# Order of TensorE's blocks at the end of each pair in the second of two attention layers

**Profiler page.** One profiled execution on the slowest core, in us unless ns is written; L12 is line 12 of the kernel. 1 busy time (PEld: TensorE's weight loads), 2 busy tenths in 40 slices (PEclk: granted clock), 3 DMA queues, 4 the chain that ended last, 5 costly groups with the idle time before them and its releaser, 6 DMA issues.

```text
span 924.6 us, 20158 instructions
## 1 busy us (share of the span) xinstructions
PE 881.2 (95%) x6773; PEld 764.1 (83%) x6774; DVE 513.5 (56%) x1257; ACT 511.7 (55%) x1450; POOL 374.0 (40%) x530
## 2 busy tenths in 40 slices
PE   6989999999999999999999987999999999999996
PEld 4567777777777779999999986899999999987653
DVE  4534434444445764434434447877777776666466
ACT  4576777777775244443343462655655555552565
POOL 3173444444443234455454551534434443443000
PEclk9999999999999799999999998999999999999998
DMA  9000000420002466777777813000000000000002
GB/s 267 1 1 2 1 1 2 146 72 1 0 2 80 138 240 234 244 245 258 232 262 246 252 61 89 25 23 13 12 23 11 12 1 2 1 1 0 1 1 91
DMA packets 36673, 76.18 MB, mean 82 GB/s; under 512 B 4941, under 2 KB 22721, under 8 KB 36481
## 3 DMA queue, kind: packets, MB, share of 16 engines
q1 hardware_dynamic: 32865, 65.11, 21.6%
q0 software_dynamic: 3744, 10.23, 3.3%
HBM read 66.02 MB, written 9.31 MB: 81 GB/s over the span
## 4 chain that ended last, share of the span: by engine, by line
PE 88%; DVE 4%; DMA 3%; issue 2%; ACT 1%; POOL 1%; SPq 0%; DVEq 0%; POOLq 0%
PE banks L1542 14%; PE banks L546 14%; PE banks L548 13%; PE banks L547 13%; PE banks L584 8%; PE banks L595 7%; PE banks L574 5%; PE banks L444 3%; PE banks L1827 2%; PE banks L515 1%; PE banks L1838 1%; PE banks L1832 1%; PE banks L1820 1%; PE banks L1532 1%; DMA region_a<-in_L_ffn_b 1%
## 5 line engine op out<-in xcount | busy, mean ns | idle before, releaser
L1098 ACT ACTIVATE region_a<-banks,negmax 128x154 f32<-128x154 f32 (+1 forms) x384 | 161.7, 434 | 29.3 <-DVE negmax L890 26.6
L1542 PE MATMUL banks<-region_b,region_a 128*128 128x128 f32 x1248 | 146.7, 276 | 1.5 <-ACT region_b L1578 1.4
L1542 PEld LDWEIGHTS banks<-region_b,region_a 128*128 128x128 f32 x1248 | 142.7, 192 | 3.2 <-ACT region_b L1578 1.7
L1242 POOL TENSOR_TENSOR region_a<-region_a,recip 128x640 f32<-128x640 f32 x64 | 80.3, 1255 | 137.4 <-DVE recip L894 137.4
L1205 POOL TENSOR_TENSOR region_a<-region_a,recip 128x512 f32<-128x512 f32 x64 | 66.7, 1042 | 134.3 <-DVE recip L894 94.9
L890 DVE TENSOR_REDUCE negmax<-banks 128x4 f32<-128x616 f32 (+1 forms) x128 | 100.5, 785 | 26.9 <-PE banks L574 14.2
L1633 DVE SCALAR_TENSOR_TENSOR region_b<-banks,region_a,region_b 128x128 f32<-128x128 f32 x156 | 43.9, 343 | 106.7 <-PE banks L1542 99.6
L584 PE MATMUL banks<-ident,region_a 128*128 128x128 f32 x640 | 95.0, 279 | 3.2 <-DVE pT_low L901 1.6
L584 PEld LDWEIGHTS banks<-ident,region_a 128*128 128x128 f32 x640 | 72.5, 141 | 16.6 <-issue 11.6
L546 PE MATMUL banks<-xT_high,Wq_high 128*128 128x256 f32 x256 | 77.8, 304 | 4.1 <-DVE xT_low L882 2.1
L1080 ACT CAST pT_high<-banks 128x640 fp32r<-128x640 f32 x64 | 44.4, 694 | 64.9 <-PE banks L584 64.9
(11 more groups left out here) (293 smaller groups left out, 2344.5 us busy)
## 6 DMA issues: line engine op xcount, KB each, us to landing
region_a<-in_L_ffn_W SPq DMA_DIRECT2D x39, 1024.0 KB
W<-in_L_ffn_W SPq DMA_DIRECT2D x1, 4096.0 KB, 17.9
W<-y_rows SPq DMA_DIRECT2D x16, 256.0 KB, 2.8
out<-x SPq DMA_DIRECT2D x8, 256.0 KB, 2.2
x<-in_x SPq DMA_DIRECT2D x1, 1536.0 KB, 13.1
region_b<-in_L_xattn_Wq SPq DMA_DIRECT2D x1, 1024.0 KB, 8.7
region_b<-in_L_xattn_Wo SPq DMA_DIRECT2D x1, 1024.0 KB, 13.6
xn_rows<-region_b SPq DMA_DIRECT2D x1, 1024.0 KB, 4.4
```

The lines of the kernel that those rows point to most:

```text
L1098: e = act.activation(into, source, ACT.Exp, bias=negmax[:, n % 2, u:u + 1], accum_out=sums[:, n % 2, u:u + 1])
L1242: pool.tensor_tensor(probs1[:, n % 2], probs1[:, n % 2], rc, ALU.mult).then_inc(sem("p_norm"), 1)
L1542: mm = pe.matmul(banks[:, 2 * r + part, m * P:(m + 1) * P], W1[r][:, k, cols], xgT[:, r, k, :], start=(k == 0), stop=(k == DK - 1))
```

**Starting point.**

| what | value |
|---|---|
| median of 3 runs | 925.53 us (922.88 to 928.38) |
| the profiled execution | 926.4 us, span 924.6 us |
| TensorE busy, PE | 881.2 us (95%) |
| VectorE busy, DVE | 513.5 us (56%) |
| ScalarE busy, ACT | 511.7 us (55%) |
| GpSimd busy, POOL | 374.0 us (40%) |
| share of PE in the chain that ended last | 88% |

**Task.**

```python
sim = jnp.einsum('hid,hjd->hij', qh, kh) * SCALE
mean = jnp.mean(sim, axis=-1, keepdims=True)
sim = (sim - mean) * ATTN_MATRIX_SCALE + mean
attn = jax.nn.softmax(sim, axis=-1)
out = jnp.einsum('hij,hjd->hid', attn, vh)
...
x = x + jnp.tanh(g_xattn[1]) * _L1_xattn_ref(_layernorm(x, axis=-1), ctx_768, ...)
```

**Change tried.** For the second layer alone. The transposes of the next pair's rows go from ahead of the step-6 scores to behind them. The step-6 values go from behind the query products of group 0 to ahead of them; the step-7 values go from the end of the step to ahead of the step-7 scores. VectorE and ScalarE copy the transposed rows in step 6 instead of step 5: ScalarE as the first thing of that step, VectorE behind the reciprocals and the maxima. The first layer keeps its order.

```diff
--- before.py
+++ after.py
@@ -726,34 +726,47 @@
                 if not first:
                     pe_pair_out(pe, L, 1, misc_ps, range(4, NC), 4 * i)
                 values(5)
-                if not last:
+                if not last and L is L0:
+                    if first:
+                        pe.wait_ge(sem("q2_sb"), 4)
+                    else:
+                        pe.wait_ge(sem("y_done"), 2 * i)
+                    pe.wait_ge(sem("xn_ready"), 2 * i + 4)
+                    pe_pair_x(pe, L)
+
+                next_scores(6)
+                if not last and L is L1:
                     if first:
                         pe.wait_ge(sem("q2_sb"), g0 + 4)
                     else:
                         pe.wait_ge(sem("y_done"), t0 + 2 * i)
                     pe.wait_ge(sem("xn_ready"), t0 + 2 * i + 4)
                     pe_pair_x(pe, L)
-
-                next_scores(6)
                 transposes(6)
                 if last and L is L0:
                     pe.wait_ge(sem("y_done"), t0 + 2 * i)
                     pe_rows(pe, 0)
+                if L is L1:
+                    values(6)
                 if not last:
                     pe.wait_ge(sem("xt2_sb"), x0 + i + 2)
                     pe_pair_q(pe, L, 0)
-                values(6)
+                if L is L0:
+                    values(6)
 
                 transposes(7)
                 if last and L is L0:
                     pe.wait_ge(sem("wr_in"), 48)
                     pe_logits(pe, 0)
                     pe_rows(pe, 1)
+                if L is L1:
+                    values(7)
                 next_scores(7)
                 if not last:
                     pe.wait_ge(sem("q2_sb"), g0 + 4 * i + 5)
                     pe_pair_q(pe, L, 1)
-                values(7)
+                if L is L0:
+                    values(7)
 
             pair_bodies(pe, L, emit)
             b = L.bodies[-1][-1]
@@ -978,6 +991,8 @@
                         reciprocals(n, s)
                         if not (last and n == 7):
                             row_max((n + 1) % 8, s + 1)
+                    if L is L1 and n == 6 and not last:
+                        pair_x_rest(i + 2)
                     if not (first and n == 0):
                         probsT_rest((n - 1) % 8, s - 1)
                     if g < 2 and mixing:
@@ -1009,7 +1024,7 @@
                             aggregate(dve, m, "in", NT, m == NT - 1)
                     if n in (3, 5) and not first:
                         add_y(dve, L, 2 * i + n // 2 - 3, n // 2 - 1, misc_ps[:, 0:D])
-                    if n == 5 and not last:
+                    if L is L0 and n == 5 and not last:
                         pair_x_rest(i + 2)
                     if n > 5 and not last and L is L1:
                         pair_q_rest(4 * i + n - 1, n - 6)
@@ -1145,13 +1160,15 @@
             def emit(i, first, last, before=None, batch=None, after=None):
                 for n in range(8):
                     s = 8 * i + n
+                    if L is L1 and n == 6 and not last:
+                        x_high(i + 2)
                     if not (first and n == 0):
                         probsT_high((n - 1) % 8, s - 1)
                     if not (last and n == 7) and not (first and n == 0 and L is L0):
                         exponentials((n + 1) % 8, s + 1)
                     if n < 2:
                         pair_q_high(4 * i + n + 3, n + 2)
-                    if n == 5 and not last:
+                    if L is L0 and n == 5 and not last:
                         x_high(i + 2)
                     if n > 5 and not last:
                         pair_q_high(4 * i + n - 1, n - 6)
```

**Effect.** Slower: a run takes 1.1% more time than it did.

The changed kernel takes 936.05 us (median of 6, 935.24 to 941.13) against 925.82 us (median of 6) of the kernel before: ratio 1.0111, 95% interval 1.0085 to 1.0136, so about 10.2 us slower. The profiled execution took 935.99 us, with a span of 934.2 us, 9.6 more than before.

The account below looks back on a forecast made before the run. TensorE was taken as the bound where the change acts. Seven pairs at 2.3 us less 4.2 us made 11.9 us slower, with later slack perhaps returning a little: 936.5 us, 930.5 to 940.5 holding it 8 times in 10.

Parts of the forecast that it names:

- the order in which both engines take their copies: Second layer: both engines copy the value bank after the query copies; the contrary case would leave only 4.2 us saved, 921 us.
- The seventh values wait about 1.7 us for the second copy of their bank: At a pair's end, seventh values overwrite the sixth values' bank; TensorE has only five transposes meanwhile and stands about 1.7 us.
- The third query products of a pair lose 0.6 us more: Next pair's first step: TensorE's work between scores and third query products shrinks from 3.80 to 2.73 us, losing about 0.6 us.
- The wait ahead of the row transposes goes: Ahead of the next pair's row transposes: six score products cover a wait of 0.7 us, six times, 4.2 us less.
- Later slack may take back a little: After the sum of 11.9 us slower: later slack may recover a little of the loss; no size given.

**Why the prediction was right, and where one of its steps was not.**

The change makes the kernel 10.2 us slower (ratio 1.0111, 1.0085 to 1.0136), 936.05 us; 936.5 was forecast. The main cause is a wait of TensorE ahead of the seventh value products at the end of each of seven pairs: they overwrite a PSUM bank that VectorE empties only after it has copied the query products. TensorE starts them 2.25 us after a block of transposes that takes 0.52 us, a loss of 1.73 us. When ScalarE and VectorE took those copies in the other order, with TensorE's program as changed, the kernel took 925.93 us, level with the kernel before (ratio 0.9997, 0.9977 to 1.0018), and the seventh value products started 0.70 us behind those transposes.

The forecast rested on the order in which both engines take their copies, read from the program, and the trace bears it out. The last sixth value product ended at 759.95, so ScalarE could have copied that bank from then on; it stood idle for 0.82 us, copied the query products at 761.43, and that bank only behind them, at 761.91. The Trainium skill, page "PSUM — Partial Sum Buffer", section "Engine vs sequencer instructions", states that the queues of ScalarE and VectorE are strictly first in, first out. The trace agrees for ScalarE, by this idle time of 0.82 us; VectorE's two copies followed in the same order, at 762.05 and 762.65.

By the steps of the forecast:

- *The seventh values wait about 1.7 us for the second copy of their bank.* Right: 1.73 us in each of seven pairs, 12.1 us. The forecast added up 2.23 us from where the query products give way to the end of the second copy: 0.85 to the start of VectorE's copy of the query products, then 0.69 for each of the two copies. Measured were 2.25: 0.82, then 0.60 from the start of one copy to that of the next, 0.68 for the second, and 0.15 until TensorE started. The copies kept their durations; that they overlap by 0.09 and the 0.15 at the end were not in the sum, and nearly cancel.
- *The third query products of a pair lose 0.6 us more, since the seventh values no longer stand ahead of them.* Right: 0.68 us, 4.8 us in all, and with the same 3.35 us from the scores' end (765.46) to the end of VectorE's copy of the query products (768.81). With the seventh values alone put back behind the query products, the third ones started 0.46 us behind their transposes, as before the change.
- *The wait ahead of the row transposes goes, six times 0.7 us, 4.2 us.* The total held by two errors that cancel. The wait occurs five times, not six: the five between 600 and 840 us are all, since the pair's end that lies ahead of that window is the first pair's. It comes from VectorE reaching late the sum that empties the bank of the pair's second output tile (`L847`; both output tiles go through the bank of the transposed rows, `misc_ps`), and in the seventh pair VectorE has no mixing work (`L833`, adding gathered rows to a later tile of `x`) to do ahead of it. The timeline of VectorE in the kernel before, ahead of the sixth and of the seventh pair's row transposes:

```profile
749.90 0.83 DVE L833 SCALAR_TENSOR_TENSOR x<-W,weight,x 128x256 f32<-128x256 f32 x1
750.66 0.41 DVE L789 BATCH_NORM_STATS2 loop_stats<-x 128x6 f32<-128x256 f32 x1
751.00 0.46 DVE L847 SCALAR_TENSOR_TENSOR x<-banks,gates,x_biased 128x256 f32<-128x256 f32 x1
...
782.53 0.42 DVE L789 BATCH_NORM_STATS2 loop_stats<-x 128x6 f32<-128x256 f32 x1
782.87 0.47 DVE L847 SCALAR_TENSOR_TENSOR x<-banks,gates,x_biased 128x256 f32<-128x256 f32 x1
```

  At 749.90 an `L833` (0.83 us) stands ahead of the statistics and of `L847`, which releases the transposes; at 782.53 it doesn't, and the row transposes at 783.39 follow the values without idle time. And each wait costs 0.80 to 0.88 us, not 0.7, counted from block to block: here the value products ahead of it reach 1.85 us (749.67 to 751.52) where they take 1.05 undisturbed. The five together are 4.2 us.
- *Later slack may take back a little.* The forecast stayed about 1 us under its sum (925.5 and 11.9 is 937.4); the slack was 1.75 us: the query products of group 0 had waited for the low part of the rows, which made 0.72 us of the block ahead of them (752.85 to 753.57). With the sixth values in between it is 0.47 us (758.15 to 758.62), seven times.

12.1 and 4.8 less 4.2 and 1.75 is 10.95 us; the stretch from the first pair's value products of step 5 to the first value products behind the last pair measured 11.04 us longer (240.52 against 229.48). That 936.5 lies within half a microsecond of the measured 936.05 is partly luck: the two new waits came to 0.8 us more than the 16.1 forecast and the slack to 0.8 us more than allowed, and the count and the size of the old wait missed in opposite directions.

One thing the forecast did not see, and which does not change its sum: the moved sixth values had filled a second dependency. The scores of the next pair's first step need the query products that were just made. With the sixth values ahead of these and the seventh values behind the scores, the scores wait instead, 0.85 us in each of seven pairs: that kernel took 928.59 us (ratio 1.0027, 0.9997 to 1.0057) where I expected 920. In the changed kernel the longer wait and the seventh values cover this one: the copy is over at 762.74, and the scores start at 764.62.

A rival explanation is that the copies of the transposed rows, moved into the same step, hold up the rest of ScalarE's and VectorE's work. It fell: with the row transposes and these copies moved alone the kernel took 928.28 us (ratio 1.0018, 0.9998 to 1.0038), and with the values moved alone 941.45 us (ratio 1.0182, 1.0143 to 1.0222).

**What to carry to other kernels.**

When blocks of the bounding engine are reordered, list for each block what it reads and what it overwrites, and follow each to its releaser in the fixed order of the copying engines: a block that is moved ahead of a producer leaves a hole behind that producer, and a block that reuses a bank waits for every copy that stands in the queue ahead of its own. Move the copies along with the blocks: here two exchanged copies were worth 10 us, while the reordering without them lost as much. Even with them the reordering gained nothing clear of the noise (ratio 0.9997), since the wait of the third query products, 0.66 to 0.68 us in each of seven pairs, stayed. Count how often a wait occurs from its rows and look at why one instance lacks it, rather than multiply by the loop's count.

**What the runs showed that I had not expected.**

A wait of TensorE costs more than the idle time that the profile shows beside it: 1.73 us from block to block against 1.55 shown for the new wait, 0.80 against 0.63 and 0.88 against 0.71 for the old one. In undisturbed flow one matmul starts 0.12 us behind another that is put down for 0.28 us, and a wait takes this overlap away too.

The Trainium skill, page "Perfetto Trace Analysis", section "Optimization Strategy", states that the same gap, repeated on the engine that should be saturated, can mean too few buffers. Here the repeated gap of 1.55 us was at a bank that is reused, and no buffer was added to remove it: exchanging the copies was enough.
